# Path layers of a routed block as three products of rounded parts, and a new order of the work around them

**Profile.** The page is one execution under the profiler, slowest core; times in us unless marked ns, Lnnn a source line. Parts: engine busy times, 40 slices in busy tenths (PEclk is TensorE's granted clock), DMA queues, the critical chain, the costliest instruction groups (busy, mean ns, idle before and its releaser), DMA issues.

```text
span 76.1 us, 1033 instructions; the slowest of 8 cores (73.3 to 76.1 us)
## 1 busy us (share of the span) xinstructions
PE 68.7 (90%) x340; PEld 53.4 (70%) x340; DVE 48.8 (64%) x152; ACT 22.7 (30%) x38; POOL 9.8 (13%) x18
## 2 busy tenths in 40 slices
PE   3993199999999999999999999999999999999920
PEld 1330189999889745894946448878888888999900
DVE  4340982459095998299053773639899949989470
ACT  0340335573859595332608433000200000000000
POOL 0030299300000000000000003002100303004000
PEclk9999857999999999999999999999999999999999
DMA  0884049999920000000000000000000000004444
GB/s 11 253 176 143 6 140 402 285 294 260 309 84 0 0 9 0 0 0 0 0 0 0 0 0 9 0 0 0 0 0 0 0 0 0 0 0 144 135 148 138
DMA packets 3223, 5.61 MB, mean 74 GB/s; under 512 B 457, under 2 KB 2706, under 8 KB 3090
## 3 DMA queue, kind: packets, MB, share of 16 engines
q1 hardware_dynamic: 2498, 4.94, 21.2%
q10 hardware_dynamic: 720, 0.60, 2.7%
HBM read 4.49 MB, written 1.05 MB: 73 GB/s over the span
## 4 chain that ended last, share of the span: by engine, by line
PE 82%; DMA 8%; DVE 2%; ACTq 1%; DVEq 1%; ACT 1%; issue 1%
PE ps_bank L855 23%; PE ps_bank L895 23%; PE ps_bank L833 9%; DMA x_sb<-x 8%; PE ps_bank L796 6%; PE ps_bank L945 5%; PE ps_bank L821 3%; PE ps_bank L803 2%; PE ps_bank L869 2%; PE ps_bank L961 1%; PE ps_bank L956 1%; DVE x_sb L677 1%; PE ps_bank L913 1%; PE ps_bank L1007 1%; PE ps_bank L971 1%; PE ps_bank L930 1%
## 5 line engine op out<-in xcount | busy, mean ns | idle before, releaser
L855 PE MATMUL ps_bank<-xm,w_sb 128*128 128x256 f32 (+1 forms) x60 | 18.8, 453 | 0.0
L895 PE MATMUL ps_bank<-w_sb,hm 128*128 128x256 f32 (+1 forms) x80 | 17.7, 380 | 0.0
L895 PEld LDWEIGHTS ps_bank<-w_sb,hm 128*128 128x128 f32 (+1 forms) x80 | 15.1, 190 | 2.1
L855 PEld LDWEIGHTS ps_bank<-xm,w_sb 128*128 128x128 f32 x60 | 10.9, 190 | 4.7 <-issue 3.8
L833 PE MATMUL ps_bank<-xn 128*128 128x257 f32 (+1 forms) x32 | 7.2, 382 | 2.8 <-ACT xn L316 2.8
L833 PEld LDWEIGHTS ps_bank<-xn 128*128 128x128 f32 x32 | 6.0, 225 | 4.1 <-ACT xn L316 3.3
L530 DVE SCALAR_TENSOR_TENSOR hm<-chosen,late_sb,ps_bank 128x512 f32<-128x512 bf16 (+1 forms) x10 | 7.1, 740 | 1.6 <-ACT ps_bank L348 1.6
L348 ACT ACTIVATE ps_bank<-ps_bank,early_sb 128x512 f32<-128x512 f32 (+1 forms) x10 | 6.4, 652 | 4.2 <-PE ps_bank L855 4.1
L1014 PE MATMUL ps_bank<-warm 128*128 128x512 bf16 x13 | 5.2, 584 | 1.2 <-DVE warm L696 1.2
L290 POOL TENSOR_TENSOR z_rstd<-z_var,minus_half 128x2 f32<-128x2 f32 x4 | 3.4, 858 | 19.3 <-DVE z_var L664 19.3
L476 DVE SCALAR_TENSOR_TENSOR xm<-xnT,early_sb,xm 128x256 f32<-128x256 f32 (+1 forms) x6 | 3.3, 570 | 3.9 <-ACT xm L329 3.9
(11 more groups left out here) (111 smaller groups left out, 93.4 us busy)
## 6 DMA issues: line engine op xcount, KB each, us to landing
attn_w_sb<-attn_w SPq DMA_DIRECT2D x1, 1280.0 KB, 9.4
late_sb<-late SPq DMA_DIRECT2D x1, 768.0 KB, 11.2
out<-x_sb SPq DMA_DIRECT2D x3, 256.0 KB, 2.9
w_sb<-w SPq DMA_DIRECT2D x1, 640.0 KB, 4.8
x_sb<-x ACTq DMA_DIRECT2D x4, 128.0 KB, 5.9
x_sb<-x SPq DMA_DIRECT2D x4, 128.0 KB, 3.7
w_sb<-w SPq DMA_DIRECT2D x1, 512.0 KB
out<-x_sb SPq DMA_DIRECT2D x2, 128.0 KB, 1.8
```

The source lines that it names most:

```text
L855: last = mm(ps_h[n][:, toks], w1_sb[:, c, chunk(j)], xm[:, c, GT * g + PT * first:GT * g + PT * (first + pairs)], start=(c == 0), stop=(c ...
L895: last = mm(ps, hm[0:r, g, j, toks], w2_sb[0:r, j, :], start=(j == 0), stop=(j == LAST))
```

**Starting point.**

| what | value |
|---|---|
| time, median of 3 runs | 78.61 us (78.07 to 78.88) |
| the profiled execution's own time | 77.91 us |
| its span on the slowest core | 76.1 us |
| TensorE matmul busy | 68.7 us (90%) |
| VectorE busy | 48.8 us (64%) |
| ScalarE busy | 22.7 us (30%) |
| GpSimd busy | 9.8 us (13%) |
| chain that ended last: TensorE, DMA, VectorE | 82%, 8%, 2% of the span |

**Computes.**

```python
def _L0_attn_ref(x, ...):                     # 32 heads of 8, linear attention (no softmax)
    q, k, v = split(x @ Wqkv_w.T + Wqkv_b)
    ctx = einsum(einsum(q, k), v)             # per head
    return group_norm(ctx) @ out_w.T + out_b
def _L0_ffn_ref(x, ...):                      # 9 paths, each 256 -> 64 -> 256
    x_mixed = k[0] * left(x) + k[1] * x + k[2] * right(x)
    h = einsum('bsd,pdm->bspm', x_mixed, W1) + b1
    stacked_paths = einsum('bspm,pmd->bspd', h, W2) + b2
    scores = tanh(x_mixed @ Wo1 + bo1) @ Wo2 + bo2
    collapsed = stacked_paths[argmax(scores)] # one path for each token
    return layernorm(x + collapsed, gamma, beta)
xn = layernorm(x)
return x + _L0_attn_ref(xn) + _L0_ffn_ref(xn)
```

**Modification.** The second path layer of all tiles, and the first path layer of the second half of the tokens, are written as three products of fp32r parts (high x high, high x low, low x high), the last chunk of the second layer as two. High parts are copies by ScalarE with rounding; low parts are differences: of W1 and the mixed tokens by VectorE, of W2 and the masked chunks by GpSimd. The masked chunks get one f32 buffer for both halves and rounded buffers for each. The order on every engine is changed; the loads of x have a semaphore for each tile, the early constants are loaded through GpSimd's queue, the load of b2 is part of that of the late constants, W2 is one load, and there are 19 warm-up matmuls in place of 13.

```diff
-WARM = 13
+WARM = 19
@@ loads
-            sp.dma_start(late_sb[:, HEAD:], late[:, HEAD:B2]).then_inc(late_in, 16)
-            sp.dma_start(w2_sb[DM:RK, LAST, :], late[DM:RK, B2:B2 + D]).then_inc(w2_in, 16)
-            sp.dma_start(w2_sb[0:DM, LAST, :], w2[0:DM, LAST, :]).then_inc(w2_in, 16)
-            sp.dma_start(w2_sb[:, 0:LAST, :], w2[:, 0:LAST, :]).then_inc(w2_in, 16)
+            sp.dma_start(late_sb[:, HEAD:], late[:, HEAD:]).then_inc(late_in, 16)
+            sp.dma_start(w2_sb[:, :, :], w2).then_inc(w2_in, 16)
...
-                    if p == 0:
-                        act.dma_start(early_sb[:, :], early).then_inc(early_in, 16)
+            pool.dma_start(early_sb[:, :], early).then_inc(early_in, 16)
@@ GpSimd
+            def hidden_low(m):
+                g, j = ORDER[m]
+                r = DM if j == LAST else P
+                pool.wait_ge(hm_hi_ready, m + 1)
+                nc.gpsimd.tensor_tensor(hm_lo[g][0:r, j, :], hm[0:r, j, :], hm_hi[g][0:r, j, :].bitcast(F32),
+                                        ALU.subtract).then_inc(hm_lo_ready, 1)
+            def w2_low(j):
+                pool.wait_ge(w2_hi_ready, 1)
+                nc.gpsimd.tensor_tensor(w2_lo[:, j, :], w2_sb[:, j, :], w2_hi[:, j, :].bitcast(F32),
+                                        ALU.subtract).then_inc(w2_lo_ready, 1)
...
             normalise_last()
+            w2_low(0) ... w2_low(3)
+            hidden_low(0) ... hidden_low(4)
             head_pow()
+            hidden_low(5) ... hidden_low(7)
             z_pow(0)
+            hidden_low(8)
+            hidden_low(9)
             z_pow(1)
@@ ScalarE
+            def w1_high(i):
+                if i == 0:
+                    act.wait_ge(w1_in, 16)
+                cols = W1_PARTS[i]
+                nc.scalar.activation(w1_hi[:, :, cols], w1_sb[:, :, cols], ACT.Copy).then_inc(w1_hi_ready, 1)
+            def w2_high():
+                act.wait_ge(w2_in, 16)
+                nc.scalar.activation(w2_hi[:, 0:LAST, :], w2_sb[:, 0:LAST, :], ACT.Copy)
+                nc.scalar.activation(w2_hi[0:DM, LAST, :], w2_sb[0:DM, LAST, :], ACT.Copy)
+                nc.scalar.activation(w2_last[:, :], w2_sb[:, LAST, :], ACT.Copy).then_inc(w2_hi_ready, 1)
+            def mixed_high(c):
+                act.wait_ge(xm_ready, DC * 2 + c + 1)
+                nc.scalar.activation(xm_hi[:, c, :], xm[:, c, GT:2 * GT], ACT.Copy).then_inc(xm_hi_ready, 1)
+            def hidden_high(m):
+                g, j = ORDER[m]
+                r = DM if j == LAST else P
+                act.wait_ge(masked, m + 1)
+                if j == LAST:
+                    nc.scalar.activation(hm_lo[g][DM:P, j, :], hm[0:DM, j, :], ACT.Copy)
+                nc.scalar.activation(hm_hi[g][0:r, j, :], hm[0:r, j, :], ACT.Copy).then_inc(hm_hi_ready, 1)
...
             transposed(2)
-            token_rows()
+            w1_high(0)
+            w1_high(1)
+            w1_high(2)
             transposed(3)
             center(2, 0, 2)
+            center(2, 1, 2)
+            attention_high(0)
             router(0)
-            center(2, 1, 2)
+            mixed_high(0)
+            token_rows()
+            mixed_high(1)
+            bias(0)
             gram_lower()
-            attention_high(0)
-            bias(0)
+            w2_high()
+            choices(0)
             bias(1)
-            choices(0)
             bias(2)
+            bias(3)
+            copy_queries_values()
+            hidden_high(0)
             attention_high(1)
...
@@ VectorE
+            def w1_low(i):
+                dve.wait_ge(w1_hi_ready, i + 1)
+                cols = W1_PARTS[i]
+                nc.vector.tensor_tensor(w1_lo[:, :, cols], w1_sb[:, :, cols], w1_hi[:, :, cols].bitcast(F32),
+                                        ALU.subtract).then_inc(w1_lo_ready, 1)
+            def mixed_low(c):
+                dve.wait_ge(xm_hi_ready, c + 1)
+                nc.vector.tensor_tensor(xm_lo[:, c, :], xm[:, c, GT:2 * GT], xm_hi[:, c, :].bitcast(F32),
+                                        ALU.subtract).then_inc(xm_lo_ready, 1)
...
             mix_right(1, 1, 1)
+            w1_low(0) ... w1_low(2)
             mix_left(2, 0, 2)
+            mix_right(2, 0, 2)
+            mix_left(2, 1, 2)
+            token_sum()
+            attention_low(0)
+            mix_right(2, 1, 2)
             centre_gram()
+            choose(0)
             key_bias()
...
@@ TensorE
+            def hidden_split(n):
+                bank_free(n)
+                j = ORDER[n][1]
+                for c in range(DC):
+                    pe.wait_ge(xm_hi_ready, c + 1)
+                    pe.wait_ge(w1_hi_ready, w1_part(j))
+                    mm(ps_h[n][:, :], w1_hi[:, c, chunk(j)], xm_hi[:, c, :], start=(c == 0), stop=False)
+                for c in range(DC):
+                    pe.wait_ge(w1_lo_ready, w1_part(j))
+                    mm(ps_h[n][:, :], w1_lo[:, c, chunk(j)], xm_hi[:, c, :], start=False, stop=False)
+                for c in range(DC):
+                    pe.wait_ge(xm_lo_ready, c + 1)
+                    last = mm(ps_h[n][:, :], w1_hi[:, c, chunk(j)], xm_lo[:, c, :], start=False,
+                              stop=(c == DC - 1))
+                last.then_inc(h_ready, 1)
...
-                    pe.wait_ge(masked, NJ * (g + 1))
+                    pe.wait_ge(hm_lo_ready, NJ * (g + 1))
...
-                for j in range(NJ):
-                    r = RK if j == LAST else P
-                    last = mm(ps, hm[0:r, g, j, toks], w2_sb[0:r, j, :], start=(j == 0), stop=(j == LAST))
+                split_mm(ps, [(hi[:, j, toks], lo[:, j, toks], w2_hi[:, j, :], w2_lo[:, j, :])
+                              for j in range(LAST)], ended=False)
+                mm(ps, hi[:, LAST, toks], w2_hi[:, LAST, :], start=False, stop=False)
+                last = mm(ps, lo[:, LAST, toks], w2_last[:, :], start=False, stop=True)
...
             warm_up()
+            transposes(0)
             gram_tile(0)
             gram_tile(1)
-            transposes(0)
+            transposes(1)
...
-            hidden(5, 0, 2)
-            maps()
+            hidden_split(5)
             means()
-            scores(1)
-            hidden(6, 0, 2)
-            route(1)
-            head_average()
+            hidden_split(6)
             quadratic_form()
-            hidden(7, 0, 2)
-            hidden(8, 0, 2)
-            hidden(9, 0, 2)
+            scores(1)
+            head_average()
+            hidden_split(7)
+            route(1)
+            hidden_split(8)
+            maps()
             head_spread()
+            hidden_split(9)
             ffn(0, 0)
             ffn(0, 1)
             output_row()
+            ffn(1, 0)
             output_map()
-            ffn(1, 0)
             ffn(1, 1)
+            attention(0, 0)
+            attention(0, 1)
             ffn(2, 0)
...
             ffn(3, 1)
-            attention(0, 0)
-            attention(0, 1)
             attention(1, 0)
```

**Forecast.** The prediction took TensorE's matmuls to bound the kernel: 78.6 us, less 7.2 (5.8 for cheaper products, about 1.4 for the warm-up), plus 2.5 (1.5 VectorE's end, 1 new stalls), gave 73.9 us, range 71.3 to 76.8.

**After the run.** Change in run time: -10.7%.

The changed kernel takes 70.16 us (median of 4 runs, 69.95 to 70.39) against 78.73 us (78.07 to 78.88) before: a ratio of 0.893, with a 95% interval of 0.887 to 0.899. Executions in which one die ran slower at a lower clock, or which took over 1.5% longer than the fastest of the same kernel, are left out of all times and comparisons here.

The account below looks back on a forecast made before the run.

Parts of the forecast that it names:

- cheaper products: Second half's first layer and the second layer: three rounded products cost less than one in f32, removing 5.8 us on the path.
- faster start: First gram tiles: six more warm-up matmuls bridge TensorE's idle stretch, after which the clock halves; about 1.4 us back.
- new limits: Added against the gain: 1.5 us for VectorE's layer-norm work and 1 us for new TensorE stalls, 2.5 us.
- The sum from the rows of before: Second half's first layer and second layer: 5 x 0.32 + 8 x 0.53 = 5.8 us removed, all on the path.
- VectorE becoming the limit at the end: VectorE, nearly full from 51 us on, gains some 4 us; layer-norm work becomes the limit there, 1.5 us added.
- new stalls of TensorE in the middle: In the middle, where masks, rounding and routing now queue, TensorE was to stall anew; 1 us added.
- The chance of 0.87 for faster: Whole kernel: faster by over 1% given 0.87, within 1% 0.05, slower 0.08.
- The strongest way to the other side: Bias, mask, rounding, GpSimd subtraction late for both halves, weight rounding delaying routing: TensorE stands over 8 us, about 80 us.

**Why the prediction was too high.**

The forecast was 73.9 us (71.3 to 76.8): 7.2 us off for cheaper products and a faster start, 2.5 us on for new limits. Measured were 70.16 us.

The main cause of the outcome is the one that was forecast: three products of rounded parts cost TensorE less than one in f32, and TensorE is the path. With the products alone put back in f32, and every rounding, subtraction and reordering kept, the kernel took 75.50 us: 5.3 of the 8.6 us. The sum from the rows of before had 5.8 (1.6 for the first layer's chunks, 4.2 for the second layer); the stretches of TensorE's work with these two layers became 1.48 and 3.99 us shorter. A tile of the second layer took 1.66 us where 1.63 was worked out, a chunk up to 1.51 where 1.40 was.

The step that failed is the 2.5 us put on against it: "1.5 us" for VectorE becoming the limit at the end, "and 1 us on new stalls of TensorE in the middle". Neither came. A second term was too small: the faster start was put at 1.4 us, and what is not the products came to 3.2. Together this is 2.5 + 1.8 - 0.5 (5.3 for 5.8 on the products) = 3.8 us, the size of the miss.

- Stalls. Behind the warm-up TensorE waits for other engines 0.4 us in all on the slowest core, for normalised tokens. Its matmuls never wait for masks, roundings, GpSimd's subtractions or routing. In the middle (from the end of the gram tiles to the second layer, 18.95 to 46.16 us before) VectorE was busy 17.5 of 27.2 us and ScalarE 14.7, GpSimd not at all; after (17.5 to 42.42 us) it is 20.7, 18.0 and 9.3 of 24.9 us. The added work went into idle time there, on three engines.
- VectorE's end. From TensorE's last step on the chain to the end of the span it is 4.1 us, 4.2 before, and TensorE has no idle time ahead of it. VectorE has indeed next to no idle time from 51.8 us to its last instruction. What the sum missed is the order: the same diff takes a subtraction of 1.22 us and a mask of 0.74 us out of this stretch, 2.0 us together, while the work it adds on VectorE lies earlier. With that subtraction put back into the stretch the kernel took 70.90 us, 0.7 us more. In that run TensorE lost as much, waiting for GpSimd, so that VectorE is the limit there is likely and not shown. Added work was charged to the one stretch that was full, without reading where the new order puts it.
- The start. Forecast were 1.4 us for six more warm-up matmuls; the stretch up to the second half became 2.3 us shorter. The cause was half right. In the kernel before, 19 warm-up matmuls alone gave 1.8 us. But in the changed kernel 13 did as well in three executions of four (70.06 us). The first tokens are there earlier because the load of 73 KB of constants no longer stands between ScalarE's token loads: with that load put back the kernel took 71.13 us, with the 13 warm-up matmuls as well 72.07 and 72.31. So the early load has two effects: TensorE starts sooner (1.0 us), and with 13 warm-up matmuls the clock stays up on all cores of the profiled execution, where it fell on four when the load was put back; the longer warm-up is a second safeguard. Undone singly the two cost 1.0 and 0 us, undone together 1.9 to 2.2. The sum took the warm-up for the whole and left the load out.

The ladder of the runs: before 78.7 to 79.0, with the longer warm-up 77.12, with the early load, the new order and all the rounding beside it 75.50, with the rounded products 70.16 us. Between 77.12 and 75.50 the load explains about 1.0; the remaining 0.6 us, which would be the order, was not isolated.

The chance of 0.87 for faster was on the right side. The strongest way to the other side, GpSimd's low parts so late that TensorE stands for 8 us, did not happen, but there was little to spare. Each of the ten subtractions took 1.28 us on average (1.1 had been estimated), 12.7 in all. The fifth, the last of the first half, landed at 42.24 us, and the second layer's first weight load, which needs it, waited for it until 42.29, while the last matmul before it still ran:

```profile
39.71 2.53 POOL L306 TENSOR_TENSOR hm_lo<-hm,hm_hi 128x512 fp32r<-128x512 f32 x2 [3.43 <-ACT hm_hi L419]
```

```profile
42.29 0.19 PEld L921 LDWEIGHTS ps_bank<-w_hi,hm_hi 128*128 128x128 f32 x1 [0.31 <-POOL hm_lo L306]
```

The tenth landed at 52.8 us, 0.6 us before the third pair of token tiles needed it. That margin exists because two attention tiles (1.7 us) were put in front of it.

The Trainium skill, "FP8 and Floating Point Precision", section "TensorE Precision Notes", says that a true f32 product takes four passes through the array. The price measured here comes near that: an f32 product of 256 columns took 0.432 us and a rounded one 0.117, a factor of 3.7, so that three rounded ones are 0.81 of one in f32.

**What to carry to other kernels.**

Where TensorE is the path and works in f32, three products of rounded parts save some of its time there (here 1.51 us for 1.72 in a chunk of 512 columns, 1.66 for 2.16 in a tile whose last chunk needs only two products), if the rounding and the subtractions fit into idle time of the other engines before the path needs them. Price added work stretch by stretch, in the new order: the same subtraction of 1.2 us on VectorE cost nothing in the middle and 0.7 us at the end. And look for what holds back the first data before paying for warm-up: a small load in front of a large one, or an in-order engine that waits for the second tile before finishing the first, can cost its delay and the clock as well.

**What the runs showed of the hardware that was not expected.**

The clock falls core by core. In the kernel before, core 1 had its first tokens at 7.55 us, kept a granted clock of 1.00 from 4 to 14 us and ended after 73.3 us; core 0 had them at 9.21, averaged 0.83 in that stretch and ended after 76.1. The clock of core 0 was 0.50, the 1.2 GHz level, while it ran its first eight gram records in 2.94 us, and 0.97 in the 6.8 us behind them. Since the metric is the slowest core, the cores with late tokens set it: the six at 0.83 ended after 75.4 to 76.1 us, the two at 1.00 after 73.3 and 73.7, and after the change the spans lie between 67.5 and 68.3. The two cores whose clock had stayed up, core 1 and core 4, gained 5.0 and 6.2 us, near the 5.3 us that the products are worth alone.

How long TensorE idled does not sort the cores. In the kernel before, core 7 idled 1.67 us and lost its clock (0.83) and core 1 idled 2.10 us and kept it; in the changed kernel with 13 warm-up matmuls core 6 idled 2.37 us and kept it:

```profile
8.57 0.92 PE L833 MATMUL ps_bank<-xn 128*128 128x257 f32 x4 [1.67 <-ACT xn L316]
```

```profile
7.55 0.92 PE L833 MATMUL ps_bank<-xn 128*128 128x257 f32 x4 [2.10 <-ACT xn L316]
```

```profile
7.84 0.63 PE L946 MATMUL ps_bank<-early_sb,xn 128*128 128x128 f32 x4 [2.37 <-POOL xn L292]
```

What does sort them is when the tokens came. In the three profiled executions with 13 warm-up matmuls (24 cores) the clock stayed at 1.00 on the fourteen cores whose first matmul on tokens began at 6.61 to 7.88 us and averaged 0.83 on the ten where it began at 8.06 to 9.21. With 19 in the kernel before it stayed at 1.00 on all eight, with first tokens up to 9.20 us. Why is not shown.

Some instructions of VectorE and GpSimd slow each other. GpSimd's last two subtractions of 128x512 took 2.53 us in the kernel after; with VectorE's own subtraction of 1.22 us moved beside them, 3.52, while that subtraction took 1.28:

```profile
50.28 2.53 POOL L306 TENSOR_TENSOR hm_lo<-hm,hm_hi 128x512 fp32r<-128x512 f32 x2
```

```profile
50.44 3.52 POOL L306 TENSOR_TENSOR hm_lo<-hm,hm_hi 128x512 fp32r<-128x512 f32 x2
```

The other way, a rounding copy of 65x256 on VectorE took 0.73 us in the kernel after, beside GpSimd's subtractions (44.5 to 48.3 us), and 0.29 us in the run with f32 products, where GpSimd was idle at that moment. VectorE's sum of a PSUM result took 0.69 us beside GpSimd's subtractions as well as without:

```profile
47.72 0.73 DVE L754 CAST row_parts<-attn_row 65x256 fp32r<-65x256 f32 x1
```

```profile
50.34 0.29 DVE L754 CAST row_parts<-attn_row 65x256 fp32r<-65x256 f32 x1
```

The Trainium skill, "GPSIMD Engine Reference", section "1. Specifications", says that GpSimd shares its SBUF interfaces with VectorE, with contention where VectorE's instruction has two SBUF inputs or runs in a two-port mode. The first pair agrees: the moved subtraction has two SBUF inputs, and the sum that was not slowed has one. The mode in which the rounding copy ran no trace shows. The skill's section "3. Performance versus the Vector engine" on that page gives a two-input operation at 1.96 times VectorE's time; here a subtraction of 128x512 took 1.28 us on GpSimd and 0.69 on VectorE, 1.9 times.
